# Four background steps instead of three between the parts of the projection loop

**Trace summary.** One profiled execution on the slowest core, in us unless ns is written; L12 is line 12 of the kernel. 1 busy time (PEld: TensorE's weight loads), 2 busy tenths in 40 slices (PEclk: granted clock), 3 DMA queues, 4 the chain that ended last, 5 costly groups with the idle time before them and its releaser, 6 DMA issues.

```text
span 3165.6 us, 40178 instructions; the slowest of 8 cores (3144.5 to 3165.6 us)
## 1 busy us (share of the span) xinstructions
PE 2498.3 (79%) x10584; PEld 786.6 (25%) x10584; DVE 1151.4 (36%) x1482; ACT 2192.9 (69%) x2481; POOL 231.4 (7%) x393
## 2 busy tenths in 40 slices
PE   3355659989788978898889888897889788988733
PEld 1122312222222222222222222222222222222211
DVE  1366221223343243324432434244323443334344
ACT  1132349999678967897779767986788677977700
POOL 4000000000100000000000000000000000010000
PEclk7566669999899989999899999998999899999966
DMA  6432230001212121211120122012111212121121
GB/s 105 107 106 83 74 78 24 21 20 40 82 36 72 38 86 38 72 35 64 57 75 25 55 67 77 30 46 82 47 60 42 70 44 63 39 79 50 59 93 40
DMA packets 89939, 188.44 MB, mean 60 GB/s; under 512 B 20579, under 2 KB 50532, under 8 KB 89476
## 3 DMA queue, kind: packets, MB, share of 16 engines
q1 hardware_dynamic: 44292, 82.81, 9.1%
q0 software_dynamic: 31616, 77.88, 8.5%
q10 hardware_dynamic: 13824, 25.17, 2.1%
HBM read 144.65 MB, written 51.64 MB: 62 GB/s over the span
## 4 chain that ended last, share of the span: by engine, by line
PE 54%; DVE 14%; ACT 10%; issue 10%; DMA 9%; POOL 1%; DVEq 0%; SPq 0%; ACTq 0%; POOLq 0%
PE PS L237 52%; ACT Psb L249 5%; DVE tA L254 3%; DVE bcast_sb L280 3%; ACT bcast_sb L249 2%; PE PS L243 2%; ACT wkr_sb L249 2%; DVE h L254 1%; DMA bcast_sb<-rden 1%; DMA h<-h 1%; DMA rotq_scr<-c0s_sb 1%; DMA x_scr<-tA 1%; DMA wbuf<-W_ffn 1%; DVE Qsb L260 1%; POOL Vsb L284 1%
## 5 line engine op out<-in xcount | busy, mean ns | idle before, releaser
L249 ACT ACTIVATE Psb<-PS 128x1024 bf16<-128x1024 f32 x1536 | 1516.9, 1041 | 353.3 <-PE PS L237 345.4
L237 PE MATMUL PS<-Psb,Vsb 128*65 128x512 bf16 x3072 | 1000.3, 409 | 111.7 <-ACT bcast_sb L249 98.2
L237 PE MATMUL PS<-Qsb,Ksb 64*128 64x512 bf16 x4096 | 827.4, 397 | 93.4 <-ACT Psb L249 68.8
L249 ACT ACTIVATE wkr_sb<-PS 128x1024 bf16<-128x1024 f32 x512 | 534.0, 1043 | 114.6 <-PE PS L237 111.2
L237 PEld LDWEIGHTS PS<-Qsb,Ksb 64*128 64x128 bf16 x4096 | 222.0, 93 | 954.0 <-issue 951.2
L237 PEld LDWEIGHTS PS<-Psb,Vsb 128*65 128x65 bf16 x3072 | 220.9, 112 | 485.5 <-issue 485.5
L237 PE MATMUL PS<-wkr_sb,Vsb 128*65 128x512 bf16 x1024 | 324.7, 399 | 2.6 <-ACT wkr_sb L249 2.6
L280 DVE RECIPROCAL bcast_sb<-bcast_sb 128x512 f32<-128x512 f32 x64 | 214.4, 3350 | 231.8 <-DMA bcast_sb<-rden 231.8
L254 DVE TENSOR_TENSOR tA<-PS,h 128x512 f32<-128x512 f32 x128 | 88.4, 691 | 555.6 <-PE PS L237 517.8
L276 DVE CAST oun_sb<-PS 64x512 bf16<-64x512 f32 x128 | 87.3, 682 | 506.5 <-PE PS L237 504.4
L237 PE MATMUL PS<-wbuf,osb 128*128 128x512 bf16 x512 | 168.7, 416 | 73.9 <-DVE tA L254 57.8
(11 more groups left out here) (88 smaller groups left out, 1367.6 us busy)
## 6 DMA issues: line engine op xcount, KB each, us to landing
h<-h SPq DMA_DIRECT2D x64, 512.0 KB, 4.0
wbuf<-wo_p POOLq DMA_DIRECT2D x32, 512.0 KB, 5.9
bcast_sb<-rden POOLq DMA_DIRECT2D x128, 128.0 KB, 2.9
x_scr<-tA POOLq DMA_DIRECT2D x32, 512.0 KB, 3.0
wbuf<-wf_p POOLq DMA_DIRECT2D x32, 512.0 KB, 5.4
h<-x_scr SPq DMA_DIRECT2D x32, 512.0 KB, 3.9
out<-tA ACTq DMA_DIRECT2D x32, 512.0 KB, 2.7
o_dram<-oun_sb ACTq DMA_DIRECT2D x64, 128.0 KB, 1.7
```

What stands on the lines that cost most here:

```text
L237: e.matmul(o, l, r, start=s1, stop=s2, tile_position=t, skip_group_check=k)),
L249: e.activation(o, i, f, scale=sc, bias=b)),
```

**Old kernel.**

| | us |
|---|---|
| time, median of 2 | 3167.58 (3164.07 to 3171.09) |
| the profiled execution, its own time | 3167.15 |
| span of its slowest core | 3165.6 |
| spans of the 8 cores | 3144.5 to 3165.6 |
| TensorE busy (matmuls) | 2498.3 (79%) |
| ScalarE busy | 2192.9 (69%) |
| VectorE busy | 1151.4 (36%) |
| projection loop, from the start to the last write of Vsb | about 405 |

**Computes.**

```python
c_kv = h @ W_dkv + b_dkv
c_q = h @ W_dq + b_dq
k = (c_kv @ W_uk + b_uk)            # 16 heads of 48
v = (c_kv @ W_uv + b_uv)            # 16 heads of 64
k_rot = (h @ W_kr + b_kr)           # 16 heads of 16, then rotary
...
attn = jax.nn.softmax(scores, axis=-1)
out = jnp.einsum('bhqk,bkhd->bqhd', attn, v)
return out.reshape(bsz, seq, H * DH) @ W_o + b_o

def simulate_quantize_int4(w):
    scale = jnp.max(jnp.abs(w)) / INT4_QMAX      # 7.0
    q = jnp.clip(jnp.round(w / scale), -8.0, 7.0)
    return q * scale
w = simulate_quantize_int4(kernel)               # 1024 x 1024
y = jnp.einsum('bsd,df->bsf', x, w) + bias
lora = jnp.einsum('bsr,rf->bsf', jnp.einsum('bsd,dr->bsr', x, a), b)
```

**Change tried.** Each of the five places in a slab takes four steps of the generator where it took three. Nothing else differs: the steps, their order and their operations are the same.

```diff
@@ -468,7 +468,7 @@
         hT_ready = V("sAC")
-        p0_step(3)
+        p0_step(4)
```

**Estimate beforehand.** The prediction took loaded projection slabs as bound by VectorE's order. It summed +20 (slabs 2 and 3), -11 (5), -12 (4), +5 (0) and 0 (1) to net +2 us, predicting 3170 us, range 3153 to 3188.

**Outcome.** The edit cost 0.58% of the run time.

| | before | after |
|---|---|---|
| time, median, us | 3167.50 (11 runs) | 3183.28 (12 runs) |
| ratio to before, 95% interval | | 1.0058 (1.0034 to 1.0081) |
| profiled execution, its own time, us | 3167.15 | 3200.82 |
| span of its slowest core, us | 3165.6 | 3199.3 |
| projection loop to the last write of Vsb, mean of 8 cores, us | 397.3 | 412.2 |

The changed kernel is slower by 15.8 us in the medians, 0.50%, and by 0.58% in the ratio.

What follows compares the result with a forecast made beforehand.

Steps and rivals of the forecast that it cites:

- The slabs that carry background work are bound by VectorE's order: Projection loop: slabs 3 and 4 take 47.15 and 46.75 us, slab 6 without background work 31.60.
- no work is removed; it moves forward: Generator's 84 steps: they end in slab 5 at 15 a slab, in slab 4 at 20, never reaching the drain.
- Slabs 2 and 3, forecast +20 us together: Five more steps each, 10.8 us of VectorE work per slab, about 1 us filling idle time: +20 us together.
- Slab 0, forecast +5 from more loads: Five more steps of loads and maxima while the DMA share is already 0.69: about +5 us.
- from 15 steps to 4: Slab 4 loses rounding steps and falls from 46.75 to about 35 us: -12.
- swaps maxima for rounding, about 0: Slab 1 of the projection loop exchanges maxima for rounding, at a cost of about 0 us.
- falls from 43.05 to about 32: -11: Slab 5 of the projection loop loses all its steps, 9 by the forecast's count, and gets 11 us shorter.
- Net +2 us, since the same VectorE work is only regrouped: Sum over the projection loop's slabs: +2 us, with attention, seven eighths of the span, the same program.
- The way to 3200 us: Slabs 0 and 1: W_ffn loads delay token loads in SyncE's order, about 15 us each; 3200 us, about 1% slower.

**Why the forecast held in its range and missed in its sum.**

A slab here is the stretch of the projection loop between the last writes of the values (Vsb) of two blocks of 512 tokens, counted from 0. Lengths are means of the 8 cores unless a core is named. A step is one piece of the background job that loads, scans and rounds W_ffn, the weight of the int4 layer, and each slab takes steps at five places. The chain is the sequence of instructions and transfers that ends last, each step of it released by the one before.

**The main cause.** The change moves the rounding of W_ffn out of slabs 4 and 5, where part of it cost next to nothing, into slabs 0 to 3, where most of it is paid in full. On core 3, in slab 5 before and in slab 3 after, the chain ran for the first 20 us of the slab through the load of the tokens, the transposes and the first projections. Rounding done meanwhile was beside it, and VectorE's rounding after that was on the chain. Slabs 3 to 5 hid 7.7 to 11.5 us of rounding each where they had any (slab 2 only 2.2 to 3.1), and a slab without rounding hides nothing. On the chain stand 65.9 us of this VectorE work before and 77.7 after. VectorE works 179.2 us in the loop before and 179.8 after; its idle time grows from 218.1 to 232.4 us, and the loop ends 14.9 us later, out of 15.8 us in the time. The largest piece is slab 5: before, 32.6 us of work and 7.4 idle in 40.0 us; after, 6.7 us of work and 28.9 idle in 35.6. So 25.9 us of work left it and it became 4.4 us shorter. Slab 4 gave back 10.7 us for 12.8 us of work. Over the loop, slabs 0 to 3 grew by 29.8 us and slabs 4 to 7 gave back 14.9.

That it is the spreading, and not the steps themselves, was shown by a variant that keeps four steps a place in slabs 0 and 1 and takes two from there on. Its slabs 0 and 1 are those of the changed kernel (158.9 and 158.8 us), the same 48 steps are left, and slabs 2 to 7 take 234.1 us where the changed kernel takes 253.6. With three steps in slabs 0 and 1 and two afterwards the loop ended 9.8 us earlier than in the kernel before, with 43.8 us of the work on the chain. Of the 22.1 us that left the chain only 9.8 were won, as TensorE's work and loads of W_ffn took its place there. That the early slabs aren't the sole cause was shown by leaving them as they were and taking four steps from slab 2 on: the loop still ended 13.8 us later.

A rival isn't separated from the spreading. Fewer steps a slab are also fewer steps at its third and fourth places, between the rotary keys and the values, where VectorE's work was on the chain in the two slabs of core 3 told above. No run moved steps between the places of a slab.

**Point by point.**

- "The slabs that carry background work are bound by VectorE's order" and "no work is removed; it moves forward": right in the main. The steps never reached the drain before attention. Of the rounding work in slabs 2 to 5, 63.0 of 95.2 us was on the chain; the forecast let only about 1 us of the added work of a slab fill idle time.
- Slabs 2 and 3, forecast +20 us together from 10.8 us of VectorE work each: measured +14.1. The work was somewhat more than that (12.9 and 12.1 us), but slab 2 filled 9.6 us of its former idle time with it.
- Slab 0, forecast +5 from more loads: measured +4.6 (2.9 us more work of VectorE, 1.7 us more idle time). Right.
- Slab 4, forecast -12 for "from 15 steps to 4": measured -10.7. Near, but with 8 steps left in the stretch and not 4. The slab had come down to its 35 us already with these.
- Slab 1, "swaps maxima for rounding, about 0": wrong, measured +11.3. It took on 11.4 us of VectorE work and its idle time did not shrink (39.6 to 39.4 us). Of that, the waits for loads of W_ffn fell by 8.9 us (27.9 to 19.0), but the wait for the scale on its way through DRAM grew by 7.3 (10.5 to 17.8).
- Slab 5, "falls from 43.05 to about 32: -11": wrong, measured -4.4. The windows behind it were cut at 337.20 and 368.80 us, while the last writes of Vsb were at 335.3 and 370.4. That made the loaded slab 2 us too long and the empty one 3.5 us too short. With the right cuts the same trace says 41.1 and 35.1. Counted by these stretches slab 5 lost 12 steps, not 9.
- "Net +2 us, since the same VectorE work is only regrouped": this is the step that failed. The sum was off by 13 us, and the range of 3153 to 3188 was wide enough to hold it. Its terms were +20, -11, -12, +5 and 0; measured, in the same order, +14.1, -4.4, -10.7, +4.6 and +11.3, which is +14.9. The premise is true of the work and false of the time.
- The way to 3200 us, "the W_ffn loads moved into slabs 0 and 1 hold up the token loads", 15 us in each: not seen. The two slabs took 15.9 us more together, and on the chain of slab 1 the token load fell from 4.6 to 2.9 us. With these slabs as before and four steps from slab 2 on, the kernel was nearly as slow.

The waits of slab 1 on one core show how the trip grew. VectorE's waits in slab 1 of core 0, before:

```profile
DVE gmax_sb L272 <- DMA wbuf<-W_ffn: 20.1, 2, 10.6
DVE stm L272 <- DMA bcast_sb<-p_scr: 10.5, 1, 10.5
DVE gmax_sb L272 <- DMA tA<-W_ffn: 9.4, 1, 9.4
```

And after:

```profile
DVE stm L272 <- DMA bcast_sb<-p_scr: 23.3, 1, 23.3
DVE gmax_sb L272 <- DMA tA<-W_ffn: 10.5, 1, 10.5
DVE tA L260 <- DMA tA<-W_ffn: 7.3, 1, 7.3
```

Most of the longer trip is a place in a queue. On the 8 cores the store of the maximum left 3.4 to 7.0 us after the maximum was ready, 5.5 on average, and within 0.1 us of it before the change. On core 3 VectorE had the maximum of all chunks ready at 110.89 us (110.73 + 0.16), but SyncE sent it off at 117.03. It had to send the block of compressed queries (cq_scr) first, and that was waiting for ScalarE until 116.55. VectorE's timeline of the changed kernel, core 3:

```profile
110.73 0.16 DVE L272 TENSOR_REDUCE gmax_sb<-gmax_sb 128x1 f32<-128x8 f32 x1
126.46 0.28 DVE L272 TENSOR_REDUCE stm<-bcast_sb 1x1 f32<-1x128 f32 x1 [15.56 <-DMA bcast_sb<-p_scr]
```

And the DMA issues of SyncE in the same stretch:

```profile
116.61 0.33 SPq L230 DMA_DIRECT2D cq_scr<-cq_buf  x1
117.03 0.38 SPq L230 DMA_DIRECT2D p_scr<-gmax_sb  x1
```

With three steps the store of the maximum fell behind the block of the rotary keys instead and left at once (134.08 us, for a maximum ready at 134.01). By the Trainium skill, "DMA: Bandwidth & Descriptors", section "Anatomy of one DMA — SWDGE (gpsimd) path", a DMA engine never waits on a semaphore, and the wait happens on the sequencer that issues it. The issues of SyncE in this trace, which is another issuing path than that section's, look the same: the store that waited held up the one behind it, on core 3 by 6.1 us.

What stays open: how the 11.3 us of slab 1 divide between the added work and the longer trip, and why the cores differ so much: core 3 had the longest slab 1 before (59.9 us) and grew by only 1.5, core 6 grew from 54.0 by 17.4. No run changed the trip alone.

**What to carry to other kernels.**

Background work that is threaded through a loop should be spread so that every round carries some of it, up to what the round can hide. A round has a floor, and the saving from an emptied round (here 4.4 us for 25.9 us of VectorE work) is much smaller than what a full round pays for the same work (10.7 us for 12.1). Before forecasting such a move, measure the lengths of the full, the half-full and the empty rounds at exact cuts and on all cores, count the steps by the same cuts, and read in the chain from which point of a round on the engine's work stands on it. That the total work stays the same says nothing of the waits.

**What was not expected.**

- An engine can be idle for half of a round, and more background work still makes the round longer. With five of the six compare-and-add pairs of each chunk left out, slab 3 had 17.6 us of VectorE work and 22.0 idle with three steps, 22.1 of work and 22.6 idle with four, and was 5.0 us longer. VectorE's rounding was not what filled it (4.8 us of it on the chain with three steps, 0.8 with four). On core 3 with four steps the load of a chunk stood behind a store that waited, and the slab's keys stood behind the chunk's absolute value on ScalarE.
- Slabs of nearly equal VectorE work differ. With four steps a place in slabs 0 and 1 and two afterwards, a slab with 21.8 us took 36.5 us and one with 22.4 took 38.1, but 30.2 us took 43.0, while in the kernel before 32.6 us fitted into 40.0. In that last one VectorE waited on average only 6.3 us for ScalarE and not at all for loads of W_ffn.
- The VectorE work left out counts less than its size: with those five pairs left out and three steps a place the loop holds 63 us less of it (116.0 against 179.2), and the loop ended 24.4 us earlier.
